# Two ScalarE instructions change places in a pipeline of attention tiles

### What does this kernel compute?

```python
q = _to_heads(plin(xm, w_q, b_q))
k = _to_heads(plin(xm, w_k, b_k))
v = _to_heads(plin(xm, w_v, b_v))
qt, kt, vt = (logmap0(q), logmap0(k), logmap0(v))
scores = jnp.einsum('bhqd,bhkd->bhqk', qt, kt) / math.sqrt(HD)
attn = jax.nn.softmax(scores, axis=-1)
out_h = expmap0(jnp.einsum('bhqk,bhkd->bhqd', attn, vt))
```

### What does the change do?

In ScalarE's turn the block that squares the rows of tile N[2] is moved ahead of the block that copies the turned queries and keys of tile N[3]. Nothing else differs: the same instructions, waits and signals.

```diff
                 def body(i, N):
+                    n = N[2]
+                    if n is not None:
+                        act.wait_ge(*g["rawd"].done(n, 2))
+                        before(act, "hsum", n)
+                        g["rsq"].mark(act.activation(sq2, raw[(i - 2) % 2], ACT.Square), n)
                     n = N[3]
                     if n is not None:
                         act.wait_ge(*g["tq"].done(n, 1))
                         before(act, "scores", n, 1)
                         g["qkT"].mark(act.activation(qkT[(i - 3) % 2], core.bank(5, 4, P), ACT.Copy), n)
-                    n = N[2]
-                    if n is not None:
-                        act.wait_ge(*g["rawd"].done(n, 2))
-                        before(act, "hsum", n)
-                        g["rsq"].mark(act.activation(sq2, raw[(i - 2) % 2], ACT.Square), n)
                     n = N[6]
```

### What does the profiler show before the change?

How to read it: one execution, slowest core, us unless ns; L and a number is a source line. 1 busy time by engine, 2 the same in 40 slices (tenths; PEclk the granted TensorE clock), 3 DMA queues, 4 the chain that set the end, 5 groups by cost and what they waited for, 6 DMA issues and landing times. The chain is left out here.

```text
span 2573.3 us, 36659 instructions
## 1 busy us (share of the span) xinstructions
PE 2238.9 (87%) x11710; PEld 1495.6 (58%) x11710; DVE 1445.1 (56%) x3712; ACT 1054.0 (41%) x2561; POOL 976.3 (38%) x942
## 2 busy tenths in 40 slices
PE   6999989998982899985699896999998989999994
PEld 3555543335771566653366563655657777777884
DVE  3445478866264888885678737566521222243455
ACT  3333344432221566664455524455432333342331
POOL 3534434332664655652466541211200000017542
PEclk9999999999995999996799998999999999999997
DMA  5700000003793000001000000000101000004456
GB/s 193 300 0 0 0 1 0 0 0 127 245 304 100 1 1 0 0 0 62 16 12 15 9 19 27 23 17 17 46 1 77 0 0 0 0 12 142 144 178 192
DMA packets 86920, 146.85 MB, mean 57 GB/s; under 512 B 9617, under 2 KB 69266, under 8 KB 85650
## 3 DMA queue, kind: packets, MB, share of 16 engines
q1 hardware_dynamic: 73746, 109.40, 13.0%
q0 software_dynamic: 13056, 36.00, 4.0%
HBM read 77.38 MB, written 67.98 MB: 56 GB/s over the span
## 5 line engine op out<-in xcount | busy, mean ns | idle before, releaser
L2807 PEld LDWEIGHTS ps<-sb 128*128 128x128 f32 x1536 | 186.4, 191 | 54.6 <-DVE sb L2865 43.4
L2807 PE MATMUL ps<-sb 128*128 128x64 f32 x1536 | 191.8, 275 | 25.9 <-DVE sb L2865 24.1
L374 POOL TENSOR_TENSOR sb<-sb 128x512 f32<-128x512 f32 x128 | 128.9, 1042 | 164.2 <-ACT sb L647 141.8
L2779 POOL COPY sb<-sb 128x512 f32 x16 | 9.8, 610 | 360.9 <-DVE sb L2865 360.9
L1721 POOL TENSOR_TENSOR sb<-sb 128x512 f32<-128x512 f32 x128 | 129.4, 1042 | 6.8 <-ACT sb L1839 6.8
L2791 PE MATMUL ps<-sb 128*128 (+1 forms) x408 | 121.5, 404 | 2.4 <-PEq L2762 2.4
L2103 PE MATMUL ps<-sb 128*128 128x512 f32 x256 | 117.8, 615 | 6.1 <-DVE sb L2295 3.7
L2524 PE MATMUL ps<-sb 128*128 128x256 f32 x512 | 113.6, 381 | 6.2 <-ACT sb L2569 6.2
L2519 PE MATMUL ps<-sb 128*128 128x512 f32 x256 | 113.6, 598 | 4.8 <-ACT sb L2569 2.9
L2112 PE MATMUL ps<-sb 128*128 128x256 f32 x512 | 113.0, 382 | 0.8 <-ACT sb L2162 0.8
L2524 PEld LDWEIGHTS ps<-sb 128*128 128x128 f32 x512 | 96.2, 190 | 25.4 <-ACT sb L2569 12.8
(11 more groups left out here) (474 smaller groups left out, 5554.3 us busy)
## 6 DMA issues: line engine op xcount, KB each, us to landing
xp<-sb SPq DMA_DIRECT2D x20, 532.0 KB, 14.8
sb<-xp SPq DMA_DIRECT2D x40, 266.0 KB, 2.8
xs<-sb SPq DMA_DIRECT2D x20, 512.0 KB, 14.6
sb<-xs SPq DMA_DIRECT2D x40, 256.0 KB, 4.4
ys<-sb SPq DMA_DIRECT2D x40, 256.0 KB, 4.0
sb<-gates SPq DMA_DIRECT2D x32, 256.0 KB, 4.8
sb<-yp SPq DMA_DIRECT2D x32, 256.0 KB, 3.1
sb<-w_exp SPq DMA_DIRECT2D x1, 4808.0 KB, 15.5
```

Of the source, the lines that this page charges most:

```text
L374: ins = pool.tensor_tensor(self.kb[j % 2][:, m, b, :, :], bc(keys(m, b), 1, HH), bc(const(self.core, "head"), 2, NS), ALU.mult)
L2807: ins = pe.matmul(gate(i, n)[:, m, :], W[n][:, KD + k, m * P:(m + 1) * P], x[:, k, :], start=False, stop=(k == KD - 1), skip_group_check=True)
```

### How long did it take before?

| what | value |
|---|---|
| median of 3 runs | 2576.05 us (2571.41 to 2620.14) |
| the profiled execution | 2575.12 us |
| its span in the trace | 2573.3 us |
| busy in the whole span: TensorE, VectorE, ScalarE, GpSimd | 87%, 56%, 41%, 38% |
| square of 768 columns, L1844 | 32 times, starts from 823.2 to 1154.8 us |
| copy of queries and keys, L1839 | 32 times, starts from 832.1 to 1167.1 us |

### Did it help?

New time over old: 0.9957, so close to no change.

| what | before | after |
|---|---|---|
| median of 15 runs | 2576.05 us | 2564.32 us |
| ratio of after to before, 95% interval | | 0.9957 [0.9948, 0.9966] |
| span of the profiled execution | 2573.3 us | 2560.0 us |
| first start of L1904 (last step of ScalarE's turn) | 882.99 us | 883.97 us |
| last start of L1904 | 1200.3 us | 1186.6 us |

The kernel is 0.43% faster, about 11 us (interval 9 to 13). The profiled executions differ by 13.3 us, and all of it lies in the stage of the tiles: its last L1904 starts 13.7 us earlier, though its first starts 1.0 us later. Medians are over all executions; the ratios and the intervals leave out the few of over 2600 us, which ran at a lower mean granted clock of TensorE (four of fifteen before, two of fifteen after).

A forecast was written before the change was run, and what follows sets the result against it. The tile stage was taken as bound by a loop through TensorE and ScalarE, about 10.5 us without TensorE's wait against 10.82; 0.2 to 0.3 us over some 26 turns, about 7 us, gave 2569 us, range 2561 to 2577.

The forecast's parts named there:

- mechanism: In the tile turns, the square starts 0.57 us sooner, so L1926 passes one GpSimd step, 1.01 us, sooner where it waits.
- the gain per turn: In the hyperbolic attention's tile stage, 0.2 to 0.3 us a turn over some 26 full turns, 5 to 8 us.
- The strongest way to a slower kernel: In the tile turns, the copy, 0.84 us later, delays GpSimd's masked copies; 0.3 us in 26 turns would give 2584 us.
- a remaining loop of about 10.5 us: In the tile turns, TensorE, ScalarE's run L1904 to L1854 and TensorE again: about 10.5 us, against a mean of 10.82.

### Why was the prediction right, and where a size was off?

**Forecast and outcome.** The forecast was 2569 us with a range of 2561 to 2577, a gain of 5 to 8 us; the time was 2564.32 us, a gain of about 11 us (ratio 0.9957 [0.9948, 0.9966]). Direction, mechanism and range held; the gain per turn was sized too small.

**The main cause.** The measured gain comes from where VectorE's short `tensor_scalar` over 51 columns (L1926) starts against GpSimd's four masked copies, which follow each other every 1.00 us. In two of every four turns of the old order it started just behind the end of one copy (0.04 us in the turn looked at) and lasted 0.93 or 1.01 us, until the next one ended. With the square first it starts 0.54 us sooner and catches the earlier end, so it finishes 1.00 us sooner. In a short turn of the old order, 0.21 us of L1926 became 0.56 us: it started sooner and ended no sooner. Four turns took 43.29 us before and 41.60 us after, which over the 24 full periods of the stage is 10.0 us of the gain, and the length went out of the turns in which L1926 had taken 0.93 and 1.01 us (11.30 to 10.69 us, 11.13 to 10.25 us).

**Shown by taking the wait away.** In the old order, with GpSimd's four copies written as eight halves, L1926 fell from 575 to 274 ns in the mean and the kernel took 2562.66 us, against 2577.47 us for the kernel before beside it. In the old order, with L1926 and the same maximum over 16 columns (L1931) written as `tensor_reduce`, they took 0.26 and 0.19 us beside the copies and the kernel took 2567.72 us. In both, four turns took 41.76 us although VectorE still idled 0.73 us or more for the square in each. Once the wait is gone, the order of square and copy is worth 0.30 or 0.31 us in four turns instead of 1.69, so about four fifths (1.39 of 1.69) of the order's worth was this wait. The total times of these pairs are coarser: with the half-length copies the new order was 3.6 us slower in the medians (2566.26 against 2562.66), with the two maxima as `tensor_reduce` 5.5 us faster (2562.24 against 2567.72).

The Trainium skill, SBUF — State Buffer, "Who interferes with whom", says that VectorE and GpSimd share a pair of ports that one of them holds for a whole instruction, that `tensor_scalar` can take the pair and that `tensor_reduce` on this chip does not. The traces agree: 1.01 us for the one, 0.26 us for the other at the same place.

**The copy is not the cost.** The strongest way to a slower kernel was that the copy, put behind the square, would delay GpSimd's masked copies. It did not: they start 1.30 us behind VectorE's L1917 in both kernels. The copy was expected to end 0.1 us ahead of them; in the turn looked at it ended at 958.96 us and they started at 959.19 us, behind two other GpSimd instructions, the first of which waits for L1917.

**The term that was mis-sized.** The gain was counted as TensorE's wait of 0.54 us before its second batch of transposes in a turn (L1776), in about every second turn, as 0.2 to 0.3 us a turn, against a remaining loop of about 10.5 us. The mean period went from 10.82 to 10.40 us, 0.42 us a turn; the short turns of the kernel before had already shown 10.40 and 10.46 us. The wait before L1776 did vanish (4.5 us in twenty turns, then 0.0), which is 0.22 us a turn. The forecast counted nothing beside it. The waits before L1785, the small matmuls that read ScalarE's L1854, shrank too, from 4.5 us in twenty turns to 2.9 in twenty-one, 0.09 us a turn; the cause of that part was not traced. The last 0.1 us a turn sits at L1776 again: where it does not wait, it starts 0.17 us before the end that the profile gives for the matmuls ahead of it (963.13 us against 960.55 + 2.75 = 963.30), and where it waits, in two turns of four, this overlap is lost as well (965.28 us against 962.00 + 2.75 = 964.75). So a wait cost more than its row of idle time says. The 24 full periods shrank by 10.0 us in sum.

**The end of the stage.** In the last seven turns the profiled execution gained another 4.7 us, and the stage's first L1904, the last step of ScalarE's turn, came 1.0 us later. About half of the 4.7 us comes with the clock: TensorE's granted clock stood at 0.51, the 1.2 GHz level, from 1186 to 1190 us before, and at 1.00, the 2.4 GHz level, from 1176 to 1180 us after, in the same last batch of head matmuls. In both kernels TensorE had idled 2.17 us ahead of the batch of transposes just before. The timelines of the two kernels, first before, then after:

```profile
1186.88 3.23 PE L1817 MATMUL ps<-sb 128*64 128x34 f32 x32 [0.28 <-ACT sb L1865]
```

```profile
1175.49 1.85 PE L1817 MATMUL ps<-sb 128*64 128x34 f32 x32 [0.47 <-ACT sb L1865]
```

The period that holds this batch was 9.15 us before and 6.84 us after. In the four kernels with the wait taken away it was 9.16 us in both orders, so the new order alone does not bring the shorter one; whether the changed kernel has it in every execution is not shown, since one was profiled. The other half lies in three earlier turns (10.78 to 10.15 us, 12.54 to 11.80, 9.29 to 8.28). Over the six traces the last seven turns took 52.4 to 57.4 us and do not sort by the order. The profiled executions differ by 13.3 us and the medians by 11.7; how much of the end of the stage is in the medians is open.

### What carries over to other kernels?

When a tiny VectorE instruction is sometimes 0.19 us and sometimes 1.01 us long, compare its end with the ends of the GpSimd instructions beside it: if they coincide, its cost is set by how it falls against GpSimd's steps, and shifting its input by half a microsecond can be worth a microsecond or nothing. Two other remedies took the wait away here in most or all turns, whatever the order: shorter GpSimd instructions beside it, and a form of the VectorE instruction that ran beside GpSimd without stretching (`tensor_reduce`). Reordering only moves the phase: after the change every turn still held an L1926 of about 0.5 to 0.7 us and an L1931 of 0.63 us. The kernels did not come out clearly faster for the one or the other (ratios 0.994 to 0.9969): in the new order the waits that were left cost 0.14 us in four turns, the difference between 41.60 us and the 41.46 us with half-length copies, and all of it in the turn in which L1926 takes 0.70 us (10.40 us, and 10.26 us with half-length copies).

### What did the runs show that was not expected?

Halving GpSimd's instructions was expected to halve the waits, to at most 0.6 us. In three turns of four L1926 took 0.19 us and L1931 0.17 us, no wait at all, and about 0.59 us in the fourth; their starts happened to fall close to the ends of the halves (965.12 us, where the second half ends at about 965.2). That this is phase and not a property of the shorter form was not tried.

All kernels with the wait removed, and the changed kernel, end at 41.4 to 41.8 us for four turns. VectorE then waits for TensorE instead: in the groups of the changed kernel with half-length copies, 900 to 1120 us, 10.8 us in 21 turns.

```profile
L1918 DVE TENSOR_TENSOR sb<-ps,sb 128x256 f32<-128x256 f32 x21 | 8.9, 425 | 10.8 <-PE ps L1755 10.8
```
